# A graph attention layer: the projection x·W by Strassen's seven products in place of eight, and what moves with it

## The chip, the cores and the metric

The kernel runs on one core of a Trainium2 chip. The metric is device time in microseconds (us), the median over runs. TensorE is called PE (PEld its weight load), VectorE DVE, ScalarE ACT, GpSimd POOL; SP is the engine that issues most of the DMAs.

## What is computed

For each of 32 batches, with x of 512 rows and 1024 columns, adj a 512×512 integer matrix, W 1024×1024, 16 heads of 64 columns:

```python
Wh = jnp.matmul(h, W)
Wh = Wh.reshape(B, N, H, F).transpose(0, 2, 1, 3)
e = leaky_relu(Wh1 + Wh2)            # Wh times a, one value a row and head
att = jnp.where(adj == 0, NEG_INF, e)
att = softmax(att, axis=-1) * adj_weight      # adj_weight is adj here
h_prime = jnp.matmul(att, Wh)
x = layernorm(x + elu(h_prime))
```

Since e is the same along a row, a row's softmax has two values, one where adj is nonzero and one where it is zero, and the second is multiplied by adj = 0. So h' is a scale for each row and head times adj·Wh: one plain product of adj with Wh, and a scale after it.

## The kernel before

Both products are made to near float32 precision out of reduced-precision (float32r) parts. Each operand is split into a high part (ACT copies it with rounding) and a low part (the operand minus the high part). The projection takes three matmuls for each 128×128×512 piece (high·high, high·low, low·high; `product`), the aggregation two (adj's high part with Wh's high and low; `aggregate`). A second way through `aggregate` also takes adj's low part, and PE chooses between the two by a value in memory (`wide_count`); with the small integers of these inputs the short way is taken.

A batch is four row tiles t of 128 rows. For a tile and a half h of the columns `product` runs over 8 pieces k, 24 matmuls, into one of four PSUM banks (`Wh_ps`). ACT copies the bank to `Wh_high`, DVE subtracts (`Wh_low`) and multiplies by a (`Wh_a`), and a DVE reduction gives `head_sum`. After the four tiles `aggregate` runs 8 groups of 8 matmuls in two banks (`hp_ps`), and DVE scales each into z (`scale_rows`). That is 192 matmuls of projection and 64 of aggregation a batch.

The ELU, the residual and the layer norm of batch b-1 are spread over the tiles of batch b: relu and exp on ACT, `add_x` on DVE (adds the x tile that SP has loaded), `residual_sum` on DVE, the square on ACT, `inverse_std` in four small POOL operations, `normalise` on ACT, and the store. Every engine's order is written out by hand. The program is straight-line for the first and the last batch, and a loop over bodies of two batches between.

Of the kernel before, what the change touches and what calls it, by code (L numbers as in the profile page):

```python
# [5 lines left out]
P = 128  # L6
# [14 lines left out]

def gat_layer(nc, x, xT, adj, adjT_rows, W, a, out):
# [5 lines left out]
    HALVES = D // BANK  # L28
    HB = BANK // F
    assert T == 4 and HALVES == 2 and B % 2 == 0 and N == BANK  # L30
# [9 lines left out]
    with ExitStack() as ctx:  # L40
# [8 lines left out]


        W_high = sb("W_high", [P, K, D], F32R)
        W_low = sb("W_low", [P, K, D], F32R)
        x_tile = sb("x_tile", [P, T, D])
        xT_tile = sb("xT_tile", [P, 2, K, P])
        xT_high = sb("xT_high", [P, 2, K, P], F32R)
        xT_low = sb("xT_low", [P, 2, K, P], F32R)
        Wh_high = sb("Wh_high", [P, T, D], F32R)
        Wh_low = sb("Wh_low", [P, T, D], F32R)
        adj_tile = sb("adj_tile", [P, T, N], I32)
        adjT_tile = sb("adjT_tile", [P, T, N], I32)  # L60
        adjT = sb("adjT", [P, T, N], F32R)
        adjT_low = sb("adjT_low", [P, T, N], F32R)
        adj_sq = sb("adj_sq", [P, N], mybir.dt.bfloat16)
        adj_sq_sum = sb("adj_sq_sum", [P, T])
        wide_row = sb("wide_row", [P, T])
        wide_rows = sb("wide_rows", [P, 1])
        wide_count = sb("wide_count", [1, 1], I32)
        wide_line = sb("wide_line", [1, P])
        z = sb("z", [P, T, D])
        elu_neg = sb("elu_neg", [P, 2, D])  # L70
        Wh_a = sb("Wh_a", [P, D])
        a_sum = sb("a_sum", [P, D])
        nonzero = sb("nonzero", [P, N], mybir.dt.bfloat16)
        cnt = sb("cnt", [P, 2, T])
# [6 lines left out]
        mass = sb("mass", [P, T, 2, H])  # L81
        denom = sb("denom", [P, T, H])
        att_scale = sb("att_scale", [P, T, H])
# [559 lines left out]
```

## Time and profile before

| | |
|---|---|
| median of 3 runs | 1890.95 us (1890.81 to 1891.54) |
| the profiled execution's time | 1890.36 us |
| its span, first to last instruction | 1888.6 us |
| PE busy | 1861.6 us, 8192 matmuls |
| DVE busy | 1405.1 us |
| ACT busy | 1006.8 us |
| POOL busy | 285.8 us |
| mean granted TensorE clock | 0.996 |

Busy times count overlapping instructions of one engine once. On DVE and ACT an instruction may start before the one ahead has ended, so the duration of one is longer than the distance between two starts; where a queue is full it is the distance that counts. Matmul durations overlap too.

### The profile page before, as it was taken

The numbers are of one execution on the slowest core, as the hardware profiler recorded it, in microseconds if no ns is written. First come the engines' busy times: TensorE is split into PE (matmuls) and PEld (weight loads), VectorE is DVE, ScalarE is ACT, GpSimd is POOL, SyncE is SP. The second block draws the span as 40 slices with busy tenths as digits, with TensorE's granted clock in tenths as the row PEclk, the third lists the DMA queues.
The fourth block names the chain that finished last, engine by engine and source line by source line (L and its number), as shares of the span: only waits on it lengthen the run. The fifth ranks groups of instructions, "written<-read, shape, count | busy, mean of one in ns | idle before, by whom it ended". The sixth has DMA issues, their size and how long they took to land.

```text
span 1888.6 us, 28011 instructions
## 1 busy us (share of the span) xinstructions
PE 1861.6 (99%) x8192; PEld 1540.3 (82%) x8192; DVE 1405.1 (74%) x2729; ACT 1006.8 (53%) x1481; POOL 285.8 (15%) x1033
## 2 busy tenths in 40 slices
PE   8999999999999999999999999999999999999996
PEld 6887888888888888888888888888888888888885
DVE  6677777777777777777777777777777777777776
ACT  4445555555555565555555555555556555555556
POOL 1111111111111111111111111111111111111112
PEclk9999999999999999999999999999999999999998
DMA  8234444345444444444444434443444444444422
GB/s 306 102 135 140 155 150 133 133 140 166 149 134 133 152 155 155 132 136 148 139 155 150 133 133 146 167 144 135 132 155 149 155 146 132 139 139 155 150 95 101
DMA packets 98085, 274.01 MB, mean 145 GB/s; under 512 B 14992, under 2 KB 14992, under 8 KB 97936
## 3 DMA queue, kind: packets, MB, share of 16 engines
q1 hardware_dynamic: 98064, 273.74, 43.8%
q8 instruction: 12, 0.20, 0.0%
q14 instruction: 9, 0.07, 0.0%
HBM read 206.57 MB, written 67.11 MB: 145 GB/s over the span
## 4 chain that ended last, share of the span: by engine, by line
PE 97%; DVE 1%; DMA 1%; ACT 1%; POOL 0%; issue 0%; SPq 0%; POOLq 0%; DVEq 0%
PE Wh_ps L234 24%; PE Wh_ps L236 24%; PE Wh_ps L235 24%; PE hp_ps L252 12%; PE hp_ps L254 12%; DMA z<-in_W 1%; DVE W_low L494 0%; POOL rstd L604 0%; POOL var_eps L602 0%; ACT z L314 0%; DVE xT_low L398 0%; ACT W_high L331 0%; DVE Wh_low L422 0%; DVE Wh_a L429 0%; DVE z L412 0%
## 5 line engine op out<-in xcount | busy, mean ns | idle before, releaser
L234 PE MATMUL Wh_ps<-W_high,xT_high 128*128 128x512 f32 x2048 | 797.8, 390 | 8.9 <-DVE xT_low L398 8.8
L236 PE MATMUL Wh_ps<-W_high,xT_low 128*128 128x512 f32 x2048 | 797.4, 389 | 0.0
L235 PE MATMUL Wh_ps<-W_low,xT_high 128*128 128x512 f32 x2048 | 797.4, 389 | 0.0
L234 PEld LDWEIGHTS Wh_ps<-W_high,xT_high 128*128 128x128 f32 x2048 | 385.0, 188 | 89.1 <-DVE xT_low L398 8.8
L235 PEld LDWEIGHTS Wh_ps<-W_low,xT_high 128*128 128x128 f32 x2048 | 385.1, 188 | 79.9
L236 PEld LDWEIGHTS Wh_ps<-W_high,xT_low 128*128 128x128 f32 x2048 | 384.9, 188 | 79.9
L252 PE MATMUL hp_ps<-Wh_high,adjT 128*128 128x512 f32 x1024 | 399.5, 390 | 1.9 <-DVE Wh_low L422 1.9
L254 PE MATMUL hp_ps<-Wh_low,adjT 128*128 128x512 f32 x1024 | 399.3, 390 | 0.0
L422 DVE TENSOR_TENSOR Wh_low<-Wh_ps,Wh_high 128x512 fp32r<-128x512 f32 x256 | 175.8, 687 | 279.3 <-ACT Wh_high L358 279.2
L486 DVE TENSOR_TENSOR z<-hp_ps,att_scale 128x512 f32<-128x512 f32 x256 | 177.0, 692 | 156.8 <-PE hp_ps L254 149.0
L320 ACT ACTIVATE elu_neg<-z,minus_mean 128x1024 f32<-128x1024 f32 x126 | 144.9, 1150 | 264.0 <-DVE minus_mean L416 264.0
L358 ACT ACTIVATE Wh_high<-Wh_ps 128x512 fp32r<-128x512 f32 x256 | 151.5, 592 | 240.4 <-PE Wh_ps L236 240.4
L252 PEld LDWEIGHTS hp_ps<-Wh_high,adjT 128*128 128x128 f32 x1024 | 192.8, 188 | 42.7 <-DVE Wh_low L422 2.7
L254 PEld LDWEIGHTS hp_ps<-Wh_low,adjT 128*128 128x128 f32 x1024 | 192.8, 188 | 40.1
L314 ACT ACTIVATE z<-z,shift,rstd 128x1024 f32<-128x1024 f32 x128 | 158.1, 1236 | 46.8 <-POOL shift L607 46.8
L588 POOL TENSOR_TENSOR cnt<-nodes,cnt 128x1 f32<-128x1 f32 x128 | 49.2, 384 | 860.2 <-DVE nonzero L511 855.7
L429 DVE TENSOR_TENSOR Wh_a<-Wh_ps,a_sum 128x512 f32<-128x512 f32 x256 | 173.7, 678 | 0.0
L434 DVE TENSOR_REDUCE head_sum<-Wh_a 128x16 f32<-128x1024 f32 x128 | 155.8, 1217 | 3.3
L398 DVE TENSOR_TENSOR xT_low<-xT_tile,xT_high 128x1024 fp32r<-128x1024 f32 x128 | 155.8, 1218 | 0.0
L406 DVE SCALAR_TENSOR_TENSOR elu_neg<-elu_neg,x_tile 128x1024 f32<-128x1024 f32 x126 | 153.3, 1216 | 0.0
L412 DVE SCALAR_TENSOR_TENSOR z<-z,elu_neg 128x1024 f32<-128x1024 f32 x126 | 153.1, 1215 | 0.0
L347 ACT ACTIVATE adjT<-adjT_tile 128x512 fp32r<-128x512 int32 x128 | 79.2, 618 | 126.0 <-PE hp_ps L254 126.0
(60 smaller groups left out, 1196.1 us busy)
## 6 DMA issues: line engine op xcount, KB each, us to landing
xT_tile<-in_xT SPq DMA_DIRECT2D x128, 512.0 KB, 5.1
x_tile<-in_x SPq DMA_DIRECT2D x128, 512.0 KB, 3.3
out<-z SPq DMA_DIRECT2D x128, 512.0 KB, 4.2
adjT_tile<-in_adjT SPq DMA_DIRECT2D x128, 256.0 KB, 3.8
adj_tile<-in_adj SPq DMA_DIRECT2D x128, 256.0 KB, 3.0
z<-in_W SPq DMA_DIRECT2D x8, 512.0 KB, 5.4
elu_neg<-in_a SPq DMA_DIRECT2D x1, 1024.0 KB, 8.3
wide_line<-wide_rows SPq DMA_DIRECT2D x32, 0.5 KB, 2.5
```

What stands on the lines that cost most here:

```text
L234: nc.tensor.matmul(bank[:], high, W_high[:, k, cols], start=(k == 0), stop=False)
L235: nc.tensor.matmul(bank[:], high, W_low[:, k, cols], start=False, stop=False)
L236: return nc.tensor.matmul(bank[:], low, W_high[:, k, cols], start=False, stop=(k == K - 1))
L252: nc.tensor.matmul(hp_ps[h][:], weights, Wh_high[:, j, cols], start=(j == 0 and part is adjT), stop=False)
L254: done = nc.tensor.matmul(hp_ps[h][:], weights, Wh_low[:, j, cols], start=False, stop=(j == T - 1 and part is adj_parts[-1]))
L314: nc.scalar.activation(z[:, t, :], z[:, t, :], ACT.Identity, bias=shift[:, t:t + 1], scale=rstd[:, t:t + 1]).then_inc(norm_ready, 1)
L398: nc.vector.tensor_tensor(xT_low[:, t % 2, :, :], xT_tile[:, t % 2, :, :], xT_high[:, t % 2, :, :].bitcast(F32), ALU.subtract).then_inc(xT ...
L406: nc.vector.scalar_tensor_tensor(place[t], place[t], -1.0, x_tile[:, t, :], ALU.add, ALU.add).then_inc(residual_ready, 1)
L422: nc.vector.tensor_tensor(Wh_low[:, t, cols], Wh_ps[2 * (t % 2) + h][:], Wh_high[:, t, cols].bitcast(F32), ALU.subtract).then_inc(Wh_low_r ...
L429: nc.vector.tensor_tensor(Wh_a[:, cols], Wh_ps[2 * (t % 2) + h][:], a_sum[:, cols], ALU.mult).then_inc(Wh_a_ready, 1)
L434: nc.vector.tensor_reduce(head_sum[:, t, :], Wh_a[:].rearrange("p (h f) -> p h f", f=F), AX.X, ALU.add).then_inc(head_sum_ready, 1)
L486: nc.vector.tensor_tensor(z[:, t, h * BANK:(h + 1) * BANK].rearrange("p (a f) -> p a f", f=F), hp_ps[h][:].rearrange("p (a f) -> p a f", f=F),
```

## The change

Two row tiles (a pair m, two pairs a batch) are now one 2×2 block product: x in four blocks x11, x12, x21, x22 of 128 rows and 512 columns of x (transposed in memory), W in four blocks B11 to B22 of 512×512. The Winograd form of Strassen's scheme takes seven products. Four products take a sum of x blocks, made by DVE (`sum_x`: Q1 = x21+x22, Q2 = Q1+x11, Q4 = Q2+x12, Q3 = x21+x11), four a sum of W blocks, made once at the start. Each product is 4 pieces k and 12 matmuls.

```diff
+P1, P2, P5, P6, P3, P7, P4 = range(7)
+STEPS = 7
+SLOTS = 3
+LEAD = 2
...
-        Wh_ps = [psum(f"Wh_ps{i}", [P, BANK]) for i in range(4)]
-        hp_ps = [psum(f"hp_ps{h}", [P, BANK]) for h in range(2)]
+        Y = [psum(f"Y{i}", [P, BANK]) for i in range(2)]
+        X, Z, U = (psum(name, [P, BANK]) for name in "XZU")
+        hp_ps = [psum(f"hp_ps{i}", [P, BANK]) for i in range(3)]
...
+            def product(m, p):
+                bank = (Y[m % 2], X, Z, Y[m % 2], Z, Y[m % 2], Y[m % 2])[p]
+                if p in (P6, P3, P7):
+                    pe.wait_ge(copied, 3 * m + p - P6 + 1)
+                if p == P4:
+                    pe.wait_ge(C_ready, 3 * m + C22 + 1)
+                pe.wait_ge(x_low_ready, g + 1)
...
+            def finish_C(m, e):
+                if e == C11:
+                    done = nc.vector.tensor_tensor(X[:], X[:], part[0][:], ALU.add)
+                elif e == C12:
+                    done = nc.vector.tensor_tensor(Z[:], Z[:], part[2][:], ALU.add)
+                else:
+                    done = nc.vector.scalar_tensor_tensor(U[:], Y[m % 2][:], -1.0, part[1][:],
+                                                          ALU.mult, ALU.subtract)
...
+            def split_x(g):
+                pool.wait_ge(x_high_ready, g + 1)
+                pool.tensor_tensor(x_low[:, g % SLOTS], x_operand(*PRODUCT_AT[g])[:],
+                                   x_high[:, g % SLOTS].bitcast(F32), ALU.subtract).then_inc(x_low_ready, 1)
...
+            def add_x(n):
+                pool.wait_ge(exp_ready, n + 1)
+                pool.dma_start(elu_place(n), x_rows[n, :, :], accum_op=ALU.add).then_inc(x_added[n % T], 16)
```

A step is one product. PE's steps of a pair are P2, P5, P6, P3, P7, the next pair's P1, and P4, so a batch is steps 0 to 13 and then `aggregate`. P6, P7 and P4 add onto the bank in which P1 was made, P3 onto P5's. Between them ACT copies the value that the bank holds into SBUF (`keep`: `part0` to `part2`), and the next product waits for the copy (`copied`); P4 waits for DVE's `finish_C` of block C22 (`C_ready`). `finish_C` makes the blocks C11, C12 and C22 in PSUM; C21 stands in the bank after P4, with a minus sign. ACT rounds each block into `Wh_high` as before, DVE makes the low part, multiplies by a in place in PSUM, and reduces from PSUM.

The low part of x moves from DVE (4 operations of 1024 columns a batch) to POOL (14 of 512, `split_x`). The addition of x to the ELU moves from DVE to an accumulating DMA that POOL issues. All batches are written out without a loop. `aggregate` has three banks, and takes the right half of the columns first. The softmax groups are tiles (0, 1) and (2, 3), where they were (0, 1, 2) and (3).

On DVE, at the end of a batch's projection and the first of its aggregation: before, two blocks of the last tile lie around the small softmax operations, and `scale_rows` follows.

```order
L531 TENSOR_REDUCE wide_count<-wide_line 1x1
L421 ISA
L422 TENSOR_TENSOR Wh_low<-Wh_ps,Wh_high 128x512
L429 TENSOR_TENSOR Wh_a<-Wh_ps,a_sum 128x512
...
L412 SCALAR_TENSOR_TENSOR z,row_sum<-z,elu_neg 128x1024
L416 TENSOR_SCALAR minus_mean<-row_sum 128x1
...
L422 TENSOR_TENSOR Wh_low<-Wh_ps,Wh_high 128x512
L429 TENSOR_TENSOR Wh_a<-Wh_ps,a_sum 128x512
```

Now, at the same place (X, Z, U, Y are the PSUM banks of the blocks, `part1` a kept copy, U the block C22, Y1 the block C21):

```order
L639 TENSOR_TENSOR Z<-Z,part2 128x512
L662 TENSOR_TENSOR Wh_low_50<-Z,Wh_high_49 128x512
L664 TENSOR_TENSOR Z<-Z,a_sum 128x512
L700 TENSOR_TENSOR adjT_low_60<-adjT_raw_59,adjT_57 128x512
L644 SCALAR_TENSOR_TENSOR U<-Y1,part1 128x512
L613 TENSOR_TENSOR xq0<-x21,x22_0 128x512
L662 TENSOR_TENSOR Wh_low_50<-U,Wh_high_49 128x512
L664 TENSOR_TENSOR U<-U,a_sum 128x512
L687 TENSOR_SCALAR adj_tile,cnt1<-adj_tile 128x512
L619 TENSOR_TENSOR xq1<-xq0,x11_0 128x512
L672 TENSOR_REDUCE head_sum<-Z 128x8
L672 TENSOR_REDUCE head_sum<-U 128x8
```

After these come five small operations of the softmax, and then L656, the low part of C21 out of Y1. The finishes, the sums for the next pair and the count of the next batch's neighbours now stand ahead of it.

On POOL, in the middle of a batch, before there are only the operations of one column for `row_bounds` and `inverse_std`:

```order
L588 TENSOR_TENSOR cnt<-nodes,cnt 128x1
L589 TENSOR_SCALAR bound<-cnt 128x1
L591 TENSOR_SCALAR bound<-cnt 128x1
L592 ISA
L593 TENSOR_TENSOR bound<-bound,neg_inf 128x2
L598 REGISTER_ALU
L599 TENSOR_TENSOR var<-sq_sum,inverse_D 128x1
```

Now operations of 512 columns and DMAs stand among them (x_low is the low part that a product takes):

```order
L854 TENSOR_TENSOR bound<-bound,neg_inf 128x2
L840 TENSOR_TENSOR x_low<-x_1,x_high 128x512
L859 DMA elu_guest_53<-in_x 128x1024
L840 TENSOR_TENSOR x_low<-x_0,x_high 128x512
L840 TENSOR_TENSOR x_low<-x,x_high 128x512
L859 DMA elu_own<-in_x 128x1024
L840 TENSOR_TENSOR x_low<-xq,x_high 128x512 x3
L864 TENSOR_TENSOR var<-sq_sum,inverse_D 128x1
```

So POOL, which no product waited for, now makes an operand of every product.

## Rows read from the trace of the kernel before

**Rows 1.** The page: busy us (share) xinstructions; the chain that ended last.
```profile
PE 1861.6 (99%) x8192; PEld 1540.3 (82%) x8192; DVE 1405.1 (74%) x2729; ACT 1006.8 (53%) x1481; POOL 285.8 (15%) x1033
...
PE 97%; DVE 1%; DMA 1%; ACT 1%; POOL 0%; issue 0%; SPq 0%; POOLq 0%; DVEq 0%
```
**Rows 2.** Windows: busy of PE, PEld, DVE, ACT, POOL; clock, DMA share, GB/s.
```profile
1000.00:1860.00 860.00, 860.00 (x3795) 712.34 (x3795) 645.52 (x1257) 461.92 (x684) 130.29 (x477) 1.00 0.43 142
```
**Rows 3.** Groups by line: busy us, mean ns of one, idle before.
```profile
L422 DVE TENSOR_TENSOR Wh_low<-Wh_ps,Wh_high 128x512 fp32r<-128x512 f32 x256 | 175.8, 687 | 279.3 <-ACT Wh_high L358 279.2
L429 DVE TENSOR_TENSOR Wh_a<-Wh_ps,a_sum 128x512 f32<-128x512 f32 x256 | 173.7, 678 | 0.0
L398 DVE TENSOR_TENSOR xT_low<-xT_tile,xT_high 128x1024 fp32r<-128x1024 f32 x128 | 155.8, 1218 | 0.0
L358 ACT ACTIVATE Wh_high<-Wh_ps 128x512 fp32r<-128x512 f32 x256 | 151.5, 592 | 240.4 <-PE Wh_ps L236 240.4
L591 POOL TENSOR_SCALAR bound<-cnt 128x1 f32<-128x1 f32 x128 | 28.3, 221 | 0.0
L416 DVE TENSOR_SCALAR minus_mean<-row_sum 128x1 f32<-128x1 f32 x128 | 19.7, 154 | 4.5
```
**Rows 4.** PE's timeline, one stall: start us, us.
```profile
173.24 0.54 PE L252 MATMUL hp_ps<-Wh_high,adjT 128*128 128x512 f32 x1 [1.92 <-DVE Wh_low L422]
173.57 0.63 PE L254 MATMUL hp_ps<-Wh_low,adjT 128*128 128x512 f32 x1
...
176.99 0.39 PE L254 MATMUL hp_ps<-Wh_low,adjT 128*128 128x512 f32 x1
```
**Rows 5.** DVE's timeline inside a batch: start us, us.
```profile
1030.47 0.69 DVE L422 TENSOR_TENSOR Wh_low<-Wh_ps,Wh_high 128x512 fp32r<-128x512 f32 x1
1031.07 0.68 DVE L429 TENSOR_TENSOR Wh_a<-Wh_ps,a_sum 128x512 f32<-128x512 f32 x1
1031.67 1.21 DVE L412 SCALAR_TENSOR_TENSOR z<-z,elu_neg 128x1024 f32<-128x1024 f32 x1
...
1032.92 0.15 DVE L416 TENSOR_SCALAR minus_mean<-row_sum 128x1 f32<-128x1 f32 x1
...
1042.28 0.21 DVE L452 TENSOR_TENSOR row_max<-e_act,bound 128x48 f32<-128x48 f32 x1
1042.52 0.21 DVE L454 TENSOR_TENSOR row_max<-row_max,bound 128x48 f32<-128x48 f32 x1
```
**Rows 6.** POOL's timeline at the end of the program.
```profile
1873.29 1.22 POOL L602 TENSOR_TENSOR var_eps<-var,eps 128x1 f32<-128x1 f32 x1
...
1880.56 0.19 POOL L602 TENSOR_TENSOR var_eps<-var,eps 128x1 f32<-128x1 f32 x1
```
**Rows 7.** DVE's timeline at the same place.
```profile
1873.25 1.21 DVE L412 SCALAR_TENSOR_TENSOR z<-z,elu_neg 128x1024 f32<-128x1024 f32 x1
```
**Rows 8.** ACT's timeline at the start: the first blocks of W.
```profile
5.34 1.06 ACT L331 ACTIVATE W_high<-z 128x1024 fp32r<-128x1024 f32 x1 [3.33 <-DMA z<-in_W]
...
7.64 1.06 ACT L331 ACTIVATE W_high<-z 128x1024 fp32r<-128x1024 f32 x1 [0.30 <-DMA z<-in_W]
8.89 1.06 ACT L331 ACTIVATE W_high<-z 128x1024 fp32r<-128x1024 f32 x1 [0.19 <-DMA z<-in_W]
```
**Rows 9.** PE's timeline: the first matmul; a jump into new code.
```profile
8.84 0.79 PE L234 MATMUL Wh_ps<-W_high,xT_high 128*128 128x512 f32 x1 [8.84 <-DVE xT_low L398]
...
1857.76 0.39 PE L252 MATMUL hp_ps<-Wh_high,adjT 128*128 128x512 f32 x1
```
**Rows 10.** The chain in order of time: PE's last piece.
```profile
1868.57 0.24 PE hp_ps L254
```
**Rows 11.** DMA queues (packets, MB) and issues (KB, us to landing).
```profile
q8 instruction: 12, 0.20, 0.0%
...
x_tile<-in_x SPq DMA_DIRECT2D x128, 512.0 KB, 3.3
wide_line<-wide_rows SPq DMA_DIRECT2D x32, 0.5 KB, 2.5
```

More of the change, by code:

```diff
@@ L238, in aggregate @@
-            def aggregate(b, first, adj_parts):
-                pe.wait_ge(adjT_low_ready, T * b + T)
+            def product(m, p):
+                g = place(m, p)
+                slot = g % SLOTS
+                bank = (Y[m % 2], X, Z, Y[m % 2], Z, Y[m % 2], Y[m % 2])[p]
+                opens = p in (P1, P2, P5)
+                if p == P1 and m >= 2:
+                    pe.wait_ge(head_sum_ready, 4 * (m - 2) + C21 + 1)
+                if p == P2 and m >= 1:
+                    pe.wait_ge(head_sum_ready, 4 * (m - 1) + C11 + 1)
+                if p == P5 and m >= 1:
+                    pe.wait_ge(head_sum_ready, 4 * (m - 1) + C12 + 1)
+                if p in (P6, P3, P7):
+                    pe.wait_ge(copied, 3 * m + p - P6 + 1)
+                if p == P4:
+                    pe.wait_ge(C_ready, 3 * m + C22 + 1)
+                pe.wait_ge(x_low_ready, g + 1)
+                for k in range(KH):
+                    if m == 0 or (m == 1 and p == P1):
+                        pe.wait_ge(W_low_ready, 1 + k // 2 if p == P1 else p + 2)
+                    high, low = x_high[:, slot, k, :], x_low[:, slot, k, :]
+                    nc.tensor.matmul(bank[:], high, W_high[:, p, k, :], start=(opens and k == 0), stop=False,
+                                     skip_group_check=not opens)
+                    nc.tensor.matmul(bank[:], high, W_low[:, p, k, :], start=False, stop=False,
+                                     skip_group_check=not opens)
+                    done = nc.tensor.matmul(bank[:], low, W_high[:, p, k, :], start=False, stop=(k == KH - 1),
+                                            skip_group_check=not opens)
+                done.then_inc(step_done, 1)
@@ L269, in batch @@
[L269 to L284 removed]
+            product(0, P1)
@@ L289, in batch @@
                 with pe.Else():
[L290 to L292 removed]
+                    aggregate(b, (adjT,))
         @block.scalar
         def _(act):
[L296 to L301 removed]
@@ L459, in exponents, with scales @@
                                         ALU.min).then_inc(softmax_step, 1)
[L461 removed]
+            def scales(b, g):
                 lo, hi = GROUPS[g]
@@ L572, in _ @@
-            over_batches(dve, batch)
+            split_W(P2)
+            sum_x(0, Q1)
+            B11, B12, V5, _ = (W_raw[:, j].rearrange("p a b -> p (a b)") for j in range(4))
+            B22, V5_B22 = (z[:, 2 * j:2 * j + 2, :].rearrange("p a b -> p (a b)") for j in range(2))
+            dve.wait_ge(W_loaded[3], 16)
+            nc.vector.tensor_tensor(V5, B11, B12, ALU.subtract).then_inc(V_ready, 1)
+            sum_x(0, Q2)
+            dve.wait_ge(V_ready, 1)
+            dve.wait_ge(W_loaded[4], 16)
@@ L574, in _ @@
+            for t in range(T):
+                residual_sum(T * (B - 1) + t)
         @block.gpsimd
@@ L624 @@
+            n = T * (B - 1)
+            for t in range(1, T):
+                add_x(n + t)
+                inverse_std(n + t - 1)
+            inverse_std(n + 3)
 def kernel(x, adj, L0_gnn_W, L0_gnn_a):
```

912 lines of the change are left out of this document (555 added, 357 removed).

## The prediction

> **What bounds the kernel now.** I read the page first, for the engine that is full and the chain that ended last: PE is 99% busy and 97% of the chain [rows 1]. Windows next, since busy matmuls overlap and only starts count: from 1000 to 1860 us PE makes 3795 matmuls in 860 us without idle time, 0.2266 us each, at the full clock [rows 2]. So 8192 matmuls are 1856 us of the 1888.6, and a batch of 256 is 58.0 us. The other 32 us are the wait for the first blocks of W [rows 9], one stall near 171 us, and 20 us from the last matmul to the end [rows 10]. In that window DVE is 75% busy, 43.5 us a batch, ACT 54%, POOL 15% [rows 2]. PE is the bound, DVE the next.
>
> **What is taken away.** Seven products of 12 matmuls for eight: 168 and 64 make 232 a batch, 52.6 us, 7424 in all, 1682 us. That is 174 us less if PE never waits. All else is cost.
>
> **What DVE gets.** What counts in a full queue is the distance between starts: 0.60 us for 512 columns, out of PSUM or not [rows 5]; two such for 1024. An operation that waits for the one just ahead takes its duration and 0.03 us (0.21 and a distance of 0.24 [rows 5]), so Wh_low and then Wh_a, which now wait for each other, are 0.72 + 0.60. A `residual_sum` with its mean is 1.4 us (1031.67 to 1032.92 and 0.15 [rows 5]). A batch gains 8 x sums and 6 finishes of 0.60 (8.4 us), 8 waits of 0.12 (1.0), and its head sums, 8 of 0.60 for 4 of 1.14 (0.2); it loses `split_x` and `add_x`, 8 of 1.14 (9.1). So DVE's work stays near 44 us, now in 52.6 instead of 58.0 us: 84%. The sum is no bound, the order may be.
>
> I walked one batch along the new order, with PE at 2.72 us a step. DVE is free at step 3, so lateness does not pass from batch to batch. The tight stretch begins with the finish of C12 of the first pair, when P3 is done (four steps, 10.9 us in), and ends with Wh_low of C21 of the second pair. In it DVE has 35 operations of 512 columns (21.2 us), 6 waits of 0.12 (0.7), 3 `residual_sum` (4.2), the small softmax and flag operations and accumulator reads (2.8), and 0.1 more for the last one, which someone waits for. It waits for ACT's rounding of a block where nothing else lies between (0.69 for the finish, 0.59 for ACT [rows 3] and two handovers, against the 0.60 after which DVE is free: 0.8 us, twice with C12 and some 0.2 for each of three others), and 1.0 for ACT's square before a count. That is 32.2 us, and ends at 43.1. PE's 14 steps end at 38.1; the first group of `aggregate` (right half, 1.8 us) does not take C21, the second takes it as its last pair, at 41.3. So PE waits **1.8 us a batch**, some of it already at P4, whose finish of C22 DVE ends near 35.1, 0.3 us before P4 wants it. What stands behind the late Wh_low is Wh_a and the first `scale_rows`, for which the fourth group waits; with three banks that comes just in time. ACT is nearly as tight: 2.5 to 3.2 us a step in the projection, and its `keep` of P6's bank is done about 1 us before P7; I count nothing for it.
>
> **What POOL gets.** 14 subtractions of 512 columns a batch, an operation that the trace shows nowhere on POOL. From below it costs what DVE needs, 0.69 us [rows 3]; from above, past 2.7 us a step POOL would itself be the bound, and the gain gone. A small `tensor_scalar` takes POOL 0.221 and DVE 0.154 us [rows 3], 1.4 times; I take 1.0 us. With the chain x sum, ACT, POOL two steps ahead of its product, this is hidden with about a microsecond to spare, and in reach of being late.
>
> It meets DVE, though. At the end of the program a POOL operation that takes 0.19 us alone took 1.22 [rows 6], beginning 0.04 us after a DVE operation with two SBUF inputs and ending as it ended [rows 7]. So POOL is held by such an operation. Whether DVE is held by POOL no row tells, POOL's operations there being too small. Bounds: nothing, or for each of the 13 DVE operations with two SBUF inputs in the stretch a whole POOL operation. If POOL is in one of its subtractions for 10 of 32 us and DVE then waits half of it, that is 13 × 0.31 × 0.5 = 2.0 us, which I take, since both engines wait for one port or neither does. The Trainium skill (SBUF — State Buffer, Who interferes with whom) says just that: whichever starts first has the port pair for its whole instruction, and a DVE instruction with two SBUF inputs contends with a POOL one that reads SBUF. By that the stretch is 2 us longer; by the row alone, which shows one direction only, nothing. The GPSIMD Engine Reference of the Trainium skill (Elementwise — side-by-side cycle accounting) gives 4497 ns against 2293 for 2048 columns, 1.96 times DVE; by that an estimate of the subtraction is 1.35 us and of the loss 3.6 us a batch instead of 2.0.
>
> **DMA, code and the accumulating add.** The bytes stay about the same, at a DMA share of 0.43 [rows 2]. The accumulating DMA takes DVE's 1.14 us away and puts a landing in its place, by x_tile's row 3.3 us [rows 11]; steps of slack lie between, except at the end. Code: before, PE's came in 12 packets in all, the loop stayed in place; now every batch is new, with a jump over the unused way of `aggregate`. The last batch before is also new code, and PE goes through its jump without a gap [rows 9, 11]. I count 0; if the target had to be fetched with PE's queue empty, it would be up to 2.5 us a batch (the landing of the smallest DMA [rows 11]).
>
> **The start and the end.** W's first 512 KB are there at 5.3 us and more come each 1.25 [rows 8]. P1 starts near 7.7 us. P2's 1 MB is there at 9.6, ACT takes 2 × 1.06 [rows 8] and DVE 2.3: P2 at 14. Then DVE makes B11-B12, Q2, V5+B22 and P5's low part, 7.4 us: P5 at 21.5. POOL makes the other two sums of W in 2048 columns, 4 us each by my price and behind DVE's two-input work: P6 at 29, P3 at 34, P4 ends at 45, where PE alone needs 21.8 for these eight. With the slow clock after such gaps (below) the start costs **24 us**. The end: 20 us as before and 3.3 for 1.2, **22 us**.
>
> **Sum.** 1682 + 24 + 22 + 32 × (1.8 + 2.0) = **1850 us** of span. The profiled execution ran 1.8 us over its span and the median was 0.6 above it: **1852 us**, rounded to 1850.
>
> **The clock.** After 1.92 us of idle PE ran its matmuls at 0.43 us apart, the 1.2 GHz level, until 176.99 [rows 4]: 3.7 us with 9 starts, 1.7 us more than at full rate. If the new stalls do this while PE waits for DVE anyway, it costs nothing, since DVE catches up in that time. If it falls into the rest of `aggregate`, it costs 1.7 a batch.
>
> **Rivals.** (a) *PE hardly waits*: DVE is not held by POOL, and my waits for ACT are overlapped. For it: the sum is 84%, and the walk alone ends 1.8 us late. With 0 to 1.8 us: 1728 to 1786 us of span, to some 1795 with a little of ACT. Chance 0.20. (b) *Slower than before*: DVE falls so late in the second pair that PE stalls at P4 and again in `aggregate`, with the low clock behind it. It decides from (1894.7 - 2.4 - 1728) / 32 = 5.1 us of lost PE time a batch; 1.8 and the loss of 3.6 us that a slow POOL would bring are over it, and so are 3.8 with 1.7 of clock: 32 × 5.5 gives 1906. Against it: each stall of PE gives DVE time, and the stretch is reset at step 3. Chance 0.22. (c) *The jump costs*: 2.5 us a batch less what PE has queued, at most 80 us, on top of a sum without POOL's hold: 1786 + 80 = 1866; it lies inside the forecast's range. (d) *No change*: within 0.2%, some 4 us, about what a measurement of this kernel can tell from none: 0.06. The forecast, a loss of 2.1 to 5.0 us a batch (1795 to 1887), has the remaining 0.52.
>
> **Range and chances.** 1765 to 1910 leaves out half of (a) and some of (b): 0.8. The forecast's own range is 1795 to 1887. Faster by over 0.2% 0.72, within 0.06, slower 0.22.
>
> **What would show it.** Right: 7424 matmuls, PE idle 3 to 5 us a batch, nearly all ahead of the second group of `aggregate` (released by Wh_low of C21) and of P4 (released by `finish_C` of U); DVE over 83% busy; two-input DVE rows spread from 0.69 up to 1.7 us while one-input rows stay at 0.69; x_low of POOL near 1.0 us alone; P3 of the first pair starting past 30 us. Wrong: stalls released by x_low of POOL or by ACT's copies in most batches, DVE waiting at `residual_sum` for the accumulating DMA, a gap at each jump with no releaser, or two-input rows at one duration.

## The result, and the profile after

| | before | after |
|---|---|---|
| median of 4 runs | 1890.88 us (1888.81 to 1891.54) | 1944.99 us (1944.92 to 1945.13) |
| ratio | | 1.0288 (95% interval 1.027 to 1.0306) |
| span of the profiled execution | 1888.6 us | 1943.2 us |
| mean granted TensorE clock | 0.996 | 0.972 |

The change makes the kernel 2.9% slower. The forecast was 1850 us in 1765 to 1910, so its sign was wrong and its range too; rival (b) is what happened.

The page answers to [rows 1]: busy us (share) xinstructions, and the chain that ended last.

```profile
PE 1765.9 (91%) x7424; PEld 1406.5 (72%) x7424; DVE 1576.6 (81%) x3051; ACT 1205.9 (62%) x1999; POOL 1016.1 (52%) x1611
...
DVE 42%; PE 39%; issue 9%; ACT 8%; DMA 1%; SPq 0%; DVEq 0%; ACTq 0%; POOL 0%; POOLq 0%
```

PE has 768 matmuls less, and PE was 97% of the chain; now DVE has the larger share. The windows of the middle answer to [rows 2] (PE, PEld, DVE, ACT, POOL; clock, DMA share, GB/s):

```profile
300.00:1750.00 1450.00, 1355.31 (x5729) 1079.71 (x5728) 1195.10 (x2354) 916.55 (x1530) 769.29 (x1237) 0.98 0.55 144
```

5729 matmuls are 24.7 batches, so 58.7 us a batch where the matmuls alone want 52.6. What PE waited for there (total us, times, longest):

```profile
PE Y L356 <- DVE U L644: 53.0, 25, 2.1
PE hp_ps L380 <- DVE Wh_low L656: 15.3, 17, 1.8
PE Y L356 <- ACT part L439: 10.8, 25, 0.4
PE hp_ps L380 <- issue: 9.0, 7, 1.7
PE Z L356 <- ACT part L439: 5.9, 25, 0.3
```

The first line is P4 of the second pair, which waits for the finish of C22, the second is the first matmul of `aggregate` that takes C21. Both stalls stand where the prediction put them, but it took the second for the larger one. "issue" is a gap with no releaser, here at the jump ahead of `aggregate`. The groups of DVE in the same stretch (busy us, mean ns) and of POOL say why they are larger:

```profile
L700 DVE TENSOR_TENSOR adjT_low<-adjT_raw,adjT 128x512 fp32r<-128x512 int32 x99 | 112.6, 1137 | 0.0
L678 DVE SCALAR_TENSOR_TENSOR z<-z,elu_guest 128x1024 f32<-128x1024 f32 x49 | 70.6, 1440 | 0.0
L687 DVE TENSOR_SCALAR_CACHE_REDUCE adj_tile<-adj_tile 128x512 f32<-128x512 f32 x99 | 67.8, 684 | 71.2 <-ACT adj_tile L470 70.4
L678 DVE SCALAR_TENSOR_TENSOR z<-z,elu_own 128x1024 f32<-128x1024 f32 x50 | 60.8, 1216 | 0.4 <-DMA elu_own<-in_x 0.4
L619 DVE TENSOR_TENSOR xq<-xq,x 128x512 f32<-128x512 f32 x49 | 42.9, 876 | 0.0
...
L662 DVE TENSOR_TENSOR Wh_low<-X,Wh_high 128x512 fp32r<-128x512 f32 x50 | 34.6, 692 | 6.8
```

```profile
L717 DVE SCALAR_TENSOR_TENSOR e_act<-head_sum 128x32 f32<-128x32 f32 x50 | 29.4, 588 | 1.5
L731 DVE TENSOR_TENSOR expo<-prob,cnt 128x32 f32<-128x32 f32 x50 | 27.3, 546 | 0.0
...
L718 DVE TENSOR_TENSOR row_max<-e_act,bound 128x32 f32<-128x32 f32 x50 | 9.6, 192 | 1.7
```

```profile
L840 POOL TENSOR_TENSOR x_low<-x,x_high 128x512 fp32r<-128x512 f32 x196 | 264.2, 1348 | 160.0 <-ACT x_high L431 160.0
```

An operation with one SBUF input (L687) or with one of its two in PSUM (L662) takes what it took before. Among those with two SBUF inputs, four `adjT_low` a batch take 0.45 us more, two `residual_sum` of `elu_guest` 0.22, two sums of x (L619) 0.19, and two each of the 32-column L717 and L731 some 0.40 and 0.36 more than their neighbour L718. That is 4.1 us a batch of DVE's time. POOL's subtraction takes 1.35 us.

These are means of a few fixed durations: in every batch the same operations are held and the others are not. The four `adjT_low` of the batch from 1050 us take 1.08, 0.68, 1.73 and 1.05 us, and of the two L717 of a batch one takes 0.98 and the other 0.19. Two holds side by side, DVE's timeline and then POOL's (start us, duration):

```profile
1068.23 1.73 DVE L700 TENSOR_TENSOR adjT_low<-adjT_raw,adjT 128x512 fp32r<-128x512 int32 x1
...
1071.31 0.98 DVE L717 SCALAR_TENSOR_TENSOR e_act<-head_sum 128x32 f32<-128x32 f32 x1
```

```profile
1068.12 1.29 POOL L840 TENSOR_TENSOR x_low<-x,x_high 128x512 fp32r<-128x512 f32 x1
1070.52 1.73 POOL L840 TENSOR_TENSOR x_low<-x,x_high 128x512 fp32r<-128x512 f32 x1 [1.11 <-ACT x_high L431]
```

Both DVE operations begin while POOL subtracts. The first ends 0.55 us after POOL's end (1069.41), nearly all of its own work; the small one ends 0.04 us after it (1072.25).

PE's stalls in three batches, answering to [rows 4] (start us, duration, in brackets the idle time and who ended it):

```profile
315.35 0.58 PE L356 MATMUL Y<-W_high,x_high 128*128 128x512 f32 x1 [2.13 <-DVE U L644]
323.28 0.50 PE L380 MATMUL hp_ps<-Wh_high,adjT 128*128 128x512 f32 x1 [0.16 <-DVE Wh_low L656]
...
373.90 0.47 PE L356 MATMUL Y<-W_high,x_high 128*128 128x512 f32 x1 [2.10 <-DVE U L644]
381.83 0.50 PE L380 MATMUL hp_ps<-Wh_high,adjT 128*128 128x512 f32 x1 [1.79 <-DVE Wh_low L656]
...
432.50 0.47 PE L356 MATMUL Y<-W_high,x_high 128*128 128x512 f32 x1 [2.10 <-DVE U L644]
437.17 0.47 PE L380 MATMUL hp_ps<-Wh_high,adjT 128*128 128x512 f32 x1 [1.70 <-issue]
...
491.04 0.47 PE L356 MATMUL Y<-W_high,x_high 128*128 128x512 f32 x1 [2.08 <-DVE U L644]
```

Read the distances between the P4 of neighbouring batches: 58.55, 58.60, 58.54 us. In the first batch the clock fell right behind P4's stall, in the second neither that nor a gap at the jump came, in the third the jump took 1.70 us. The period is the same each time, and only the wait for C21's Wh_low is shorter by what PE had lost. So neither PE's clock nor the jump sets the period. What does is a loop, read from the batch at 1050 us: DVE's stretch, with ACT's roundings in it, begins at 1049.99 as PE's P3 ends and runs to the end of C21's Wh_low at 1085.73, 35.7 us; from there PE needs until 1108.5 for the rest of `aggregate` and the next four products. What PE loses inside the stretch costs nothing, as long as it has caught up by the end of it. I call the median distance between the same instruction of neighbouring batches **the period** below, read from the timeline of ACT's L492: 58.55 us after. Before it was the 58.0 us of PE's own work.

### The profile page after: what moved, and what is told of

It is laid out like the page before. It is cut to its first block, busy times and chain, and to the rows that moved or that the text cites. A ratio compares the mean times of both kernels' runs of the same rounds, so it can differ in the third digit from the quotient of the medians.

```text
span 1943.2 us, 24859 instructions
## 1 busy us (share of the span) xinstructions
PE 1765.9 (91%) x7424; PEld 1406.5 (72%) x7424; DVE 1576.6 (81%) x3051; ACT 1205.9 (62%) x1999; POOL 1016.1 (52%) x1611
## 3 DMA queue, kind: packets, MB, share of 16 engines
q8 instruction: 93, 1.52, 0.3%
## 4 chain that ended last, share of the span: by engine, by line
DVE 42%; PE 39%; issue 9%; ACT 8%; DMA 1%; SPq 0%; DVEq 0%; ACTq 0%; POOL 0%; POOLq 0%
PE hp_ps L380 11%; PE hp_ps L382 10%; DVE z L678 6%; DVE adjT_low L700 6%; DVE head_sum L672 6%; DVE Wh_low L662 5%; ACT Wh_high L458 4%; PE Z L360 3%; PE Z L358 3%; PE Z L356 3%; DVE xq L619 3%; DVE U L644 2%; DVE Z L639 2%; DVE Wh_low L656 2%; PE Y L356 2%
## 5 line engine op out<-in xcount | busy, mean ns | idle before, releaser
L356 PE MATMUL Y<-W_high,x_high 128*128 128x512 f32 x1024 | 416.6, 407 | 97.7 <-DVE U L644 72.0
L840 POOL TENSOR_TENSOR x_low<-x,x_high 128x512 fp32r<-128x512 f32 x256 | 344.9, 1347 | 214.1 <-ACT x_high L431 214.1
L358 PE MATMUL Y<-W_low,x_high 128*128 128x512 f32 x1024 | 410.1, 400 | 0.0
L360 PE MATMUL Y<-W_high,x_low 128*128 128x512 f32 x1024 | 408.8, 399 | 0.0
L840 POOL TENSOR_TENSOR x_low<-xq,x_high 128x512 fp32r<-128x512 f32 x192 | 266.6, 1389 | 186.7 <-ACT x_high L431 186.7
L380 PEld LDWEIGHTS hp_ps<-Wh_high,adjT 128*128 128x128 f32 x1024 | 194.1, 190 | 95.8 <-DVE Wh_low L656 32.5
L360 PEld LDWEIGHTS Y<-W_high,x_low 128*128 128x128 f32 x1024 | 199.0, 194 | 43.4
L358 PEld LDWEIGHTS Y<-W_low,x_high 128*128 128x128 f32 x1024 | 198.8, 194 | 40.0
L356 PE MATMUL Z<-W_high,x_high 128*128 128x512 f32 x512 | 204.7, 400 | 20.6 <-ACT part L439 16.0
L358 PE MATMUL Z<-W_low,x_high 128*128 128x512 f32 x512 | 200.9, 392 | 0.0
L360 PE MATMUL Z<-W_high,x_low 128*128 128x512 f32 x512 | 200.8, 392 | 0.0
L687 DVE TENSOR_SCALAR_CACHE_REDUCE adj_tile<-adj_tile 128x512 f32<-128x512 f32 x128 | 87.6, 684 | 94.3 <-ACT adj_tile L470 93.2
```

Of the source, the lines that this page charges most:

```text
L356: nc.tensor.matmul(bank[:], high, W_high[:, p, k, :], start=(opens and k == 0), stop=False, skip_group_check=not opens)
L358: nc.tensor.matmul(bank[:], high, W_low[:, p, k, :], start=False, stop=False, skip_group_check=not opens)
L360: done = nc.tensor.matmul(bank[:], low, W_high[:, p, k, :], start=False, stop=(k == KH - 1), skip_group_check=not opens)
L380: nc.tensor.matmul(bank[:], weights, Wh_high[:, j, cols], start=(j == 0 and part is adjT), stop=False)
L840: pool.tensor_tensor(x_low[:, g % SLOTS], x_operand(*PRODUCT_AT[g])[:], x_high[:, g % SLOTS].bitcast(F32), ALU.subtract).then_inc(x_low_re ...
```

## The experiments

Each ran against the kernel before on the same chip (1889.0 to 1890.4 us; four chips in all). The expectations name theories by letters. A: DVE is late in its stretch, for the greater part because POOL's subtraction holds its operations with two SBUF inputs. B: the order on DVE and the handovers between engines set the pace whatever POOL does. C: only P4's wait is a loss. D: a low part made on POOL comes too late. E: the jump costs. F: a relief in one place comes back as a hold or a wait in another.

| kernel | us | ratio (95% interval) | period |
|---|---|---|---|
| e1_pool_quarter | 1824.29 | 0.9652 (0.9636 to 0.9668) | 54.74 |
| e2_adj_late | 1926.34 | 1.0199 (1.0182 to 1.0216) | 58.00 |
| e3_scales_late | 1921.91 | 1.0171 (1.0154 to 1.0188) | 57.89 |
| e4_before_pool | 1899.01 | 1.0051 (1.0035 to 1.0068) | 58.38 |
| e5_relieved | 1936.90 | 1.0255 (1.0238 to 1.0272) | 58.1 |
| e6_all | 1956.10 | 1.0357 (1.0340 to 1.0375) | 58.92 |
| e7_no_branch | 1947.12 | 1.0311 (1.0293 to 1.0329) | 58.54 |
| e8_w_sums | 1938.66 | 1.0262 (1.0244 to 1.0279) | 58.57 |
| e9_count | 1948.85 | 1.0315 (1.0298 to 1.0332) | 58.34 |
| e10_no_adj_low | 1861.94 | 0.9855 (0.9838 to 0.9871) | 55.58 |
| e11_one_input | 1910.90 | 1.0109 (1.0092 to 1.0126) | 57.31 |
| e12_adj_if | 1867.18 | 0.9880 (0.9864 to 0.9897) | 56.00 |
| e13_if_scales | 1842.96 | 0.9748 (0.9732 to 0.9764) | 55.33 |
| e14_floor | 1766.58 | 0.9350 (0.9334 to 0.9366) | 52.86 |
| e15_count_clean | 1981.09 | 1.0484 (1.0466 to 1.0501) | 59.7 |
| e16_best | 1902.33 | 1.0064 (1.0047 to 1.0081) | 57.2 |

The batches of e5, e15 and e16 are unequal by 2 to 4 us (e5's from 57.9 to 59.7 in the window), so their medians are rough.

### The hold, taken away, made alone, and told from the work

**e1_pool_quarter.** POOL subtracts the first of a product's four pieces k alone (128 of 512 columns), and PE takes it for all four: the low part of x in the products is wrong, everything else stays.

```diff
-                pool.tensor_tensor(x_low[:, g % SLOTS], x_operand(*PRODUCT_AT[g])[:],
+                pool.tensor_tensor(x_low[:, g % SLOTS, 0:1], x_operand(*PRODUCT_AT[g])[:, 0:1],
```

> POOL subtracts only a quarter (128 of 512 columns) of each product's low part, and the third matmul of each piece takes that quarter every time; the rest of the low part is left out of the result. Same matmuls, same order, same waits. Theory A (DVE is late at U and at C21's low part, and 3 to 4 us of that is POOL's subtraction holding its two-input operations): the rows of adjT_low fall from 1.13 to under 0.80 us, the idle before P4 from 2.1 to under 1 us, and the time falls by 2.5 to 4 us a batch, to 1815 to 1865 us. Theory B (the order on DVE and the handovers with ACT make it late whatever POOL does): the rows get shorter but the time stays over 1920 us.

DVE's instructions are the same, and their durations go back:

```profile
L700 DVE TENSOR_TENSOR adjT_low<-adjT_raw,adjT 128x512 fp32r<-128x512 int32 x104 | 76.5, 736 | 0.0
...
L678 DVE SCALAR_TENSOR_TENSOR z<-z,elu_guest 128x1024 f32<-128x1024 f32 x52 | 63.6, 1223 | 0.0
```

PE no longer waits for U at P4, and waits for Wh_low 18.3 us in the window. The period falls by 3.8 us, near the 4.1 counted above. 121 us of time are more than the whole loss against before. POOL's results also come earlier here, but that cannot be the gain: in the changed kernel neither PE nor DVE waits for `x_low`, and DVE waits for an accumulating DMA only 0.4 us in the window.

**e4_before_pool.** The kernel before, with one thing of the change: the low part of x on POOL, 4 operations of 1024 columns a batch.

```diff
             def split_x(n, t):
-                dve.wait_ge(xT_high_ready, n + 1)
-                nc.vector.tensor_tensor(xT_low[:, t % 2, :, :], xT_tile[:, t % 2, :, :],
+                pool.wait_ge(xT_high_ready, n + 1)
+                pool.tensor_tensor(xT_low[:, t % 2, :, :], xT_tile[:, t % 2, :, :],
```

> The kernel before, with the low part of x (4 operations of 1024 columns a batch) moved from DVE to POOL and nothing else. Theory A: POOL's operation takes 2.4 to 2.8 us, DVE's two-input rows (add_x 1.22, residual_sum 1.22, adjT_low 0.69) get a part of them held and rise by 0.1 to 0.4 us in the mean, and since DVE was 75% busy and sheds 4.5 us a batch, PE still does not wait: 1885 to 1900 us. Theory B (POOL does not hold DVE): the same time, with these rows unchanged. Theory D (the low part on POOL comes too late for its product): PE waits for xT_low, over 1910 us.

In the kernel before DVE's `adjT_low` is

```profile
L516 DVE TENSOR_TENSOR adjT_low<-adjT_tile,adjT 128x512 fp32r<-128x512 int32 x100 | 68.5, 685 | 0.0
```

and here

```profile
L506 DVE TENSOR_TENSOR adjT_low<-adjT_tile,adjT 128x512 fp32r<-128x512 int32 x100 | 204.3, 2043 | 0.0
...
L406 DVE SCALAR_TENSOR_TENSOR z<-z,elu_neg 128x1024 f32<-128x1024 f32 x100 | 121.2, 1212 | 0.0
```

```profile
L571 POOL TENSOR_TENSOR xT_low<-xT_tile,xT_high 128x1024 fp32r<-128x1024 f32 x100 | 278.6, 2786 | 378.4 <-ACT xT_high L300 378.4
```

So POOL alone can hold DVE, which the trace of before could not show: three times the duration, 5.4 us a batch. Most of it costs nothing, since DVE had 14.5 us a batch to spare [rows 2], but not all: the last held `adjT_low` (2.9 us) stands shortly ahead of the first `scale_rows`, and the group of `aggregate` that needs that bank again starts late.

```profile
PEld hp_ps L252 <- DVE z L480: 12.3, 25, 1.5
```

The period is 58.38 us for 58.03. The first matmul starts at 9.95 us, released by POOL's `xT_low`, where it started at 8.84 [rows 9]. So of the 8.4 us of span that the kernel is longer, 1.1 are the start and 7.3 lie between the first and the last matmul. The time is inside the expected range, and "PE still does not wait" was not quite so. The Trainium skill (SBUF — State Buffer, Who interferes with whom) states this hold in both directions; the two traces agree with it.

**e10_no_adj_low** leaves out `split_adj` and the jump, so adj's low part isn't made (the products don't take it for these inputs). **e11_one_input** keeps four DVE operations of 512 columns in its place that read one operand, a maximum over the raw adj; adj's low part is wrong in it.

```diff
-                nc.vector.tensor_tensor(adjT_low[:, t, :], adjT_raw[:, t, :], adjT[:, t, :].bitcast(F32),
-                                        ALU.subtract).then_inc(adjT_low_ready, 1)
+                nc.vector.tensor_reduce(adjT_low[:, t, 0:8], adjT_raw[:, t, :].rearrange("p (h f) -> p h f", f=F),
+                                        AX.X, ALU.max).then_inc(adjT_low_ready, 1)
```

> The low part of adj (four two-input operations a batch on DVE, 1.13 us each with POOL's hold) is left out, and with it the long way of the aggregation, which alone reads it. Theory A: 3 of the 4 lie in the stretch, so 3.4 us a batch of it goes: 1830 to 1850 us, with the idle before P4 under 0.5 us. Theory F: less than 2 us a batch, over 1885 us, since the other two-input operations take over the hold.

> The four operations of adj's low part are replaced by reductions over the same 512 columns, which take DVE as long (0.68 us alone) but read one operand; adj's low part is left out. DVE's amount of work stays. Theory A (the hold): they run at 0.69 us instead of 1.13, 1.4 us a batch of the stretch goes, 1890 to 1910 us. Theory B (only the amount of work counts): no change, 1940 to 1950. Theory F: between, 1915 to 1935, with other two-input rows longer than before.

With the second operand gone and the work kept (676 ns each) the period falls by 1.24 us; with the work gone too, by 2.97. So of these four operations 1.24 us are the hold and 1.73 the work (e10 leaves out the jump as well; e7 below finds nothing for it). The times miss the expectations all the same: e11 is 1 us over its range, and e10 lies between its theories: 2.97 of the 3.4 us that it counted on were won, and seven batches of the window are 1.4 us longer than the rest (last section). That 1.24 is less than the 1.8 that their durations lose, since the hold moves on to whoever is next:

```profile
L678 DVE SCALAR_TENSOR_TENSOR z<-z,elu_own 128x1024 f32<-128x1024 f32 x51 | 74.0, 1450 | 0.0
```

which was 1216 ns, and is 1741 in e10.

**e14_floor** is e1 and e10 together, with what both leave out.

> Both of the runs that left something out, together: POOL subtracts a quarter, adj's low part and the long way are out. Theory A: the savings nearly add where waits are left, PE's idle time goes under 0.7 us a batch, and what is over 7424 matmuls is the start and the end: 1755 to 1785 us. Theory B (a pace of handovers between the engines that neither touches): over 1810 us.

PE waits 2.4 us in the whole window of 1450 us, the period is 52.86, and the time 1766.6 us. Less of the hold and less of DVE's work together bring the middle back to PE's own pace: what is left of the loss is 0.3 us a batch, so no handover with ACT, a DMA or POOL keeps PE waiting by itself. PE's waits for ACT's copies (0.2 and 0.4 us a batch after) lie inside DVE's stretch, and are gone here and in e10.

### The order of DVE's work

**e2_adj_late** puts the fourth `split_adj` behind the finish of C22, **e3_scales_late** the `scales` of tiles 0 and 1 (five small operations, L731 to L739) behind C21's Wh_low.

```diff
-                    if i in (4, 7, 9, 11):
-                        split_adj(b, (4, 7, 9, 11).index(i))
+                    if i in (4, 7, 9, 12):
+                        split_adj(b, (4, 7, 9, 12).index(i))
```

```diff
-                    if i == 13:
-                        scales(b, 0)
                 split_Wh(2 * b + 1, C21)
+                scales(b, 0)
```

> The fourth adjT_low stands one step later on DVE, behind the finish of block C22 for which P4 waits. Theory A (what counts is when DVE ends the whole stretch up to C21's low part, from which nothing is taken): the idle before P4 falls by some 1.1 us and the idle in the aggregation grows by as much; time within 10 us of 1945. Theory C (the wait before P4 is itself the loss, and what follows has room): 1.1 us a batch less, 1900 to 1915 us.

> The last five softmax operations of the first group (1.9 us with POOL's hold) stand behind C21's low part and Wh_a, ahead of the first scaling, where they stood ahead of them. Theory A: PE's wait for C21's low part (1 to 1.8 us) goes, the first scaling ends where it did, and the fourth group of the aggregation has 1 us of room for that; 0.9 to 1.5 us a batch less, 1897 to 1917 us. Theory C (only P4's wait is a loss): no change, 1940 to 1950.

PE's waits in e2:

```profile
PE hp_ps L380 <- DVE Wh_low L656: 44.3, 25, 2.2
PE Y L356 <- DVE U L644: 28.8, 25, 1.2
```

P4 waits 0.97 us less a batch, and the group that takes C21 more, so only 0.55 of period is won: the two stalls are one lateness. The time lies between both expectations. In e3 nobody waits for Wh_low and P4 waits 53.0 us as it did; the period is 0.66 less, and the time 5 us over A's range. The clock is low 17 times in e3 and once in e2 within the window (13 times after), and their periods hardly differ.

**e9_count** looks at adj for the count of neighbours in steps 1 and 3 instead of 2 and 12, the last of which is in DVE's full stretch, and at one tile more in `aggregate`'s time (the small load for `wide_count` goes one step later with it); **e5_relieved** is e9 and the second `residual_sum` at step 3 instead of 6; **e6_all** is e5 with e2 and e3. **e15_count_clean** puts the count's first tile among the tiles of `aggregate`, with step 2 as it was, and **e16_best** is that with e13 (below). The core of e9, of e5's further move, and of e15:

```diff
-            if b > 0 and i == 2:
-                return ((b, 3),)
-            if b + 1 < B and i == 12:
-                return ((b + 1, 0),)
+            if b > 0 and i in (1, 3):
+                return ((b, 2 + i // 2),)
...
-                    if b > 0 and i in (0, 6, 9, 10):
-                        residual_sum(n + (0, 6, 9, 10).index(i))
+                    if b > 0 and i in (0, 3, 9, 10):
+                        residual_sum(n + (0, 3, 9, 10).index(i))
```

```diff
-            return ((b + 1, 1 + t // 2),) if b + 1 < B and t in (0, 2) else ()
+            return ((b + 1, (0, 1, 1, 2)[t]),) if b + 1 < B and t in (0, 1, 3) else ()
```

> Only the counts of neighbours are moved (first one from step 12 to the aggregation, the last two to steps 1 and 3); the residual sum stays. Theory A with what the two-move run showed (its residual sum at step 3 waited 2.5 us for the accumulating DMA, and U's finish of the first pair came late as well): without that wait, the count's 0.7 us and its wait of up to 2 us in the stretch are saved: 1880 to 1915 us. Theory F (work that is moved only meets POOL's subtraction elsewhere, and the two engines fall into another step with each other): over 1930 us.

> Nothing is left out; two pieces of DVE's work leave the stretch between C12's finish and C21's low part: the count of the next batch's neighbours (0.7 us and a wait for ACT's square of up to 2 us) goes to the aggregation and to step 1 and 3, and the residual sum of tile 1 (1.6 us) goes from step 6 to step 3, where DVE is idle for 1.8 us before C12's finish. Theory A (DVE's lateness in that stretch is the loss): 2.5 to 4 us a batch less, 1815 to 1865 us. Theory B (handovers between the engines set the pace, not the amount of work ahead): over 1920 us.

> The same two moves, with the fourth adjT_low behind C22's finish and the first group's scales behind C21's low part. Nothing is left out. Theory A: PE's waits nearly go, the time is that of 7424 matmuls (1682), a start of 40, an end of 26 and under 1.5 us a batch: 1750 to 1800 us. If instead the moved scales only hand their wait on to the fourth group of the aggregation, it is no faster than the run with the two moves alone.

> The changed kernel with only the count of step 12 moved out to the aggregation (the one of step 2 stays where it is, so that the first pair gets nothing more). Nothing is left out. Theory A with C12's and U's finish of the first pair as a second deadline (the misses before put work in the first pair): the stretch is shorter by the count and its wait for ACT, the first pair is as it was: 1 to 2 us a batch less, 1885 to 1915 us. Theory F: over 1930 us.

> The conditional low part of adj, the late scales and the moved count together. Nothing is left out. Theory A: faster than each, 1795 to 1825 us. Theory F: no faster than the first two together, over 1840.

All five were to be faster, and none reached its expectation. DVE's waits in e5, and then in e15:

```profile
DVE z L676 <- DMA elu_guest<-in_x: 61.6, 25, 3.2
```

```profile
DVE adj_tile L685 <- ACT adj_tile L468: 102.9, 48, 2.4
DVE z L676 <- DMA elu_own<-in_x: 49.7, 24, 2.6
```

The accumulating DMA has not landed at step 3, and `residual_sum` blocks all of DVE's queue behind it: in e5 both pairs' P4 wait for U (71.3 us in 48 times). In e15 the count's square stands on ACT ahead of the exp of tile 0 and waits for its own load (147.5 us, 48 times), so the DMA is issued late, X's finish is late (ACT waits 147.4 us for it) and P3 too (43.9). In e9 the count leaves the end and P4 of both pairs waits (68.4 us, 49 times). The first pair of a batch had no room either. e16 has e15's waits again (P3 32.5 us, DVE for `elu_own` 62.3), and loses 1.8 us of period against e13. Why e6 is slower than e5, though e2's and e3's moves each gained alone, no run shows.

### The jump and the start

**e7_no_branch** drops the second way of `aggregate`, **e8_w_sums** makes one column of POOL's two sums of W, so two operands of W are wrong.

```diff
-                wide = pe.value_load(wide_count[0:1, 0:1], min_val=0, max_val=N)
-                with pe.If(wide > 0):
-                    aggregate(b, (adjT, adjT_low))
-                with pe.Else():
-                    aggregate(b, (adjT,))
+                aggregate(b, (adjT,))
```

```diff
-                pool.tensor_tensor(B12, B22, B12, ALU.subtract)
+                pool.tensor_tensor(B12[:, 0:1], B22[:, 0:1], B12[:, 0:1], ALU.subtract)
```

> The changed kernel without the choice between the two ways of the aggregation: the value is made but not read, the long way is not in the program. Theory E (the jump over the long way costs PE a fetch, 1.6 us in every third batch by the idle time without a releaser): if it is not hidden behind DVE, 0.4 to 0.6 us a batch less, 1925 to 1932 us. Theory A: DVE's late C21 low part stands right behind it, so the time is the same within 8 us, 1937 to 1948.

> POOL's two sums of W blocks at the start, of 2048 columns, cut to one column each, so that two of the seven W operands are not the right ones; all else the same. Theory A (the start is 40 us late because POOL and DVE hold each other there: DVE's operations of 2.3 us took 6.7 and 4.9): 10 to 16 us less, 1929 to 1935 us. Rival (the start is set by the loads of W): 1940 to 1945 us.

e7 changes nothing (period 58.54): the gaps at jumps lie inside PE's wait for Wh_low. In e8 P4 of the first pair starts at 51.66 us where it was 61.02, and the second batch 11.6 us earlier than after, so that much of the start are POOL's sums of W. The span is only 7.4 us shorter (the time 6.3, between both expectations): five batches instead of two are some 1.4 us longer, each with the clock fallen late in the batch (last section).

### A faster kernel

**e12_adj_if** makes adj's low part only if a value in memory says that it is wanted, as PE does with its products. **e13_if_scales** adds e3.

```diff
+                wide = dve.value_load(wide_count[0:1, 0:1], min_val=0, max_val=N)
+                with dve.If(wide > 0):
+                    nc.vector.tensor_tensor(adjT_low[:], adjT_raw[:], adjT[:].bitcast(F32),
+                                            ALU.subtract).then_inc(adjT_low_ready, 1)
+                with dve.Else():
+                    nc.vector.tensor_copy(adjT_low[:, 0, 0:1], half_power[:]).then_inc(adjT_low_ready, 1)
```

> Nothing is left out: DVE reads the same value as PE and makes adj's low part (one operation of 2048 columns) only where the long way is taken; otherwise one column. Theory A: the saving of the run without adj's low part less the read and the jump on DVE (under 1 us): 1835 to 1870 us, faster than the kernel before. If a jump on DVE costs a fetch of 2 us or more in the stretch: 1880 to 1920.

> The conditional low part of adj, and the first group's scales behind C21's low part. Nothing is left out. There PE still waits 1.3 us a batch for C21's low part and 0.9 for U. Theory A: the first of these goes, 0.7 to 1.3 us a batch less: 1822 to 1845 us. Theory F (each relief only lets the next wait appear): over 1858 us.

e13 is 2.5% faster than before and 5% than the change, and leaves nothing out. It is timed with inputs that need no low part of adj; where it is wanted, DVE has an operation of 2048 columns more, and no run has timed that. The times of e12 and e13 are inside their ranges. PE's waits in e13:

```profile
PE Y L356 <- DVE U L644: 23.4, 27, 1.2
PE hp_ps L380 <- DVE z L752: 10.7, 39, 0.3
PE hp_ps L380 <- issue: 8.3, 7, 1.6
```

The move of `scales` brings 0.67 us of period here and 0.66 in e3. The hold is still there (`elu_own` takes 1742 ns).

## Why the prediction was wrong

**Right.** 7424 matmuls and 1682 us if PE never waits (e14: a period of 52.86 against 52.6). The two places of the stalls and their releasers, though not their shares: nearly all the wait was to be for C21's Wh_low, and P4's is the larger (53.0 for 15.3 us). The size of DVE's lateness without the hold: 1.8 us a batch forecast, and e1, which has nearly no hold, has a period 2.2 over 52.6; the stretch was walked at 32.2 us, and is 35.7 less 4.1 of hold. That one-input operations are spared. That nothing is lost by ACT's `keep` but 0.2 and 0.4 us a batch. That a slow clock costs nothing while PE waits for DVE anyway. Of the signs, "PE idle 3 to 5 us a batch" came true (3.8 in the window) and did not tell the outcomes apart: the period lost 6.0, since the first matmuls behind a stall start further apart (0.3 us for 0.23), and they run for a while at 1.2 GHz in 13 of the 25 batches. DVE's share stayed under its sign, 81% for 83.

**The step that failed** is the price of the hold under "What POOL gets": 13 operations × 0.31 × 0.5 = 2.0 us a batch. Measured: 4.1 by durations, all of it in the stretch, and 3.8 by e1's period. So the mechanism was right and its price half of what it is; the 2 us a batch that are missing are most of the error. Two factors of it were off. The subtraction was taken at 1.0 us, scaled from one-column operations [rows 3]; it is 1.35. And the 13 operations counted left out the softmax: a 32-column operation that finds POOL in its subtraction waits for its end like a large one (0.98 against 0.19 us, one of two), 1.5 us a batch in all. The mean overlap of 0.31 × 0.5 is no description of it either: of the 13, five are held in each batch and eight are not, and the five cost 2.7 us. The 1.35 us had stood there as an estimate from the Trainium skill (GPSIMD Engine Reference, Elementwise — side-by-side cycle accounting), with a loss of 3.6, and the sum did not use it; the trace agrees with the first, and is near the second.

**The sum again**, in us of span (6.0 is the period of 58.55 less 52.57):

| term | predicted | measured | over |
|---|---|---|---|
| 32 batches beyond PE's own time | 32 × 3.8 | 32 × 6.0 | 70 |
| start | 24 | 39, what the others leave | 15 |
| last matmul to the end | 22 | 26.0 | 4 |
| odd batches | 0 | 2 × 1.35, and some 1.6 in the last | 4 |

1850 and 93 are the 1943 of the trace. Rival (b) had its threshold at 5.1 us of lost PE time a batch, and 6.0 is over it. I held against it that "each stall of PE gives DVE time". The trace shows the opposite way round: from C12 to Wh_low DVE waits only for ACT, 2.2 us in the batch at 1050, and never for PE, so PE's stalls gave it nothing to catch up with. The low clock, which (b) put behind the stalls, had no part in the period.

**The start.** POOL's two sums of W were priced at 4 us each. DVE and POOL meet there in operations of 2048 columns (DVE's, then POOL's timeline: start us, duration):

```profile
22.27 2.28 DVE L601 TENSOR_TENSOR W_low<-W_raw,W_high 128x2048 fp32r<-128x2048 f32 x1
24.47 6.65 DVE L598 SCALAR_TENSOR_TENSOR W_low<-z,W_high 128x2048 fp32r<-128x2048 f32 x1
31.05 2.28 DVE L779 TENSOR_TENSOR a_sum<-a_pair 128x1024 f32<-128x1024 f32 x1
33.36 4.94 DVE L624 TENSOR_TENSOR xq<-xq,x 128x512 f32<-128x512 f32 x1
```

```profile
22.43 6.55 POOL L884 TENSOR_TENSOR W_raw<-z,W_raw 128x2048 f32<-128x2048 f32 x1 [2.83 <-DVE z L768]
28.93 3.31 POOL L840 TENSOR_TENSOR x_low<-xq,x_high 128x512 fp32r<-128x512 f32 x1
32.21 5.54 POOL L893 TENSOR_TENSOR W_raw<-z,W_raw 128x2048 f32<-128x2048 f32 x1
```

POOL's sum begins while DVE's first operation runs, and ends at 28.98. DVE's next one begins as the first ends, and ends 2.14 us after POOL's sum, about the 2.28 that it takes alone: so they took turns, each whole. POOL's sum by itself is then some 4.5 us by this estimate (24.55 to 28.98), near the 4 forecast; what was not counted is that DVE stands still for it. A DVE operation of 512 columns takes 4.94 behind the second sum. P3 of the first pair, forecast at 34, starts at 45.35 after 8.47 us without work. In e8, without POOL's two sums, the same two DVE operations take 2.28 and 0.69 us, and the start is 11.6 us shorter: that is 11.6 of the 15 us. The rest stayed open.

**The end.** [rows 10] was read as the last matmul; it is only PE's last piece in the chain. The last matmul of before starts at 1872.04 us, so its end is 16.6 us and not 20, and 26.0 after (1917.22 to 1943.2). DVE's timeline there, after:

```profile
1928.93 1.23 DVE L678 SCALAR_TENSOR_TENSOR z<-z,elu_last 128x1024 f32<-128x1024 f32 x1 [7.87 <-DMA elu_last<-in_x]
...
1934.61 1.23 DVE L678 SCALAR_TENSOR_TENSOR z<-z,elu_own 128x1024 f32<-128x1024 f32 x1 [4.26 <-DMA elu_own<-in_x]
```

With nothing to hide them, the accumulating DMAs stand bare. Their landing was priced by x_tile's 3.3 us [rows 11]; on POOL's queue it is, in the page's DMA issues (KB, us to landing)

```profile
elu_own<-in_x POOLq DMA_DIRECT2D x63, 512.0 KB, 5.6
elu_guest<-in_x POOLq DMA_DIRECT2D x62, 512.0 KB, 7.5
```

**The other rivals.** (a) fell with the hold; the sum of 84% that spoke for it was an average over the batch. (c) was half right: gaps of 1.2 to 1.7 us at a jump come in six of the 25 batches of the window, but behind DVE they cost nothing (e7). The page answers to [rows 11] with `q8 instruction: 93, 1.52, 0.3%`, 93 packets of code for 12.

## What to carry to other kernels

Before moving work from DVE to POOL, list every DVE operation with two SBUF inputs that will run meanwhile, the small ones too, and charge each with up to the rest of one POOL operation at its real duration; the engine that was relieved may end with less time than it had. Where an engine's stretch is full, read its period and not the stalls of the engine that waits: moving one operation out of a stretch only pays if it meets no in-order queue or landing in the next one. The gain of fewer matmuls is had only as far as the next engine's work goes down with it: here the version that pays is the one that also leaves out work of DVE that the inputs don't need. (The kernel before has nothing to gain from that, as PE does not wait for DVE there in the middle; this is argued from its trace, and was not run.)

## What the runs showed of the hardware

- A hold falls on the operation that stands beside POOL's, by program order. In e4 three of the four `adjT_low` of each batch are held (2.29 to 2.90 us) and the first never (0.69), 75 of 100 in all; `add_x` and `residual_sum`, with two SBUF inputs as well, never are (1216 and 1212 ns).
- POOL's operations of 512 columns with two inputs take 1.35 us in the mean and 1.30 where DVE does not hold them; of 1024 columns 2.79 and 2.42 (e4). DVE's take 0.69 and 1.22. The issue of one of POOL's DMAs keeps it 0.93 us.
- After the same stall of 2.1 us at P4 the granted clock was 0.50 (1.2 GHz) for about 3.4 us in 11 of the 25 batches of the window, and 1.00 in the others; what decides it stayed open. Where it fell at P4, the period was the same. In two other batches it fell behind the wait for C21's Wh_low (1.78 us without work, low from 909.5 us; 1.80, low from 1438.5), and those two are 1.35 us longer: from there PE's own work is next, and nothing hides it. The same is so in e7 (four batches), e8 (four in the window) and e10 (seven, 1.4 us each): every batch that is this much longer has the clock fallen behind that wait.
